# Query and key projections as pairs of half contractions

## The diff under test

Features of `ht` are put in another order: the even ones on partitions 0 to 63, the odd ones on 64 to 127 (the normalised rows are written in that order before they are turned). A projection is now a pair of products with a contraction over 64 partitions each: one of the even inputs, one of the odd ones, both with the 64 weight columns twice. The pair needs both banks at once, and its two matmuls of 512 columns are cut in pieces of 256 that alternate between the halves. The tables of cosines and sines are laid out to match, so that the rest of the rotation is as before. The fourth product moves up beside the third in the order of TensorE and of VectorE. The load of the weight rows is split in two, one half issued by ScalarE, and the tables are loaded in more pieces.

```diff
--- before.py
+++ after.py
@@ -102,9 +102,17 @@
     ("p2", b - 1), ("p3", b - 1), ("n1", b + 1), ("p0", b), ("h2", b - 2), ("p1", b),
     ("n2", b - 1)])
 
+HALF = D // 2
+
+
+def halves(ap):
+
+    return ap.rearrange("p (i two) -> p two i", two=2)
+
+
 Q_USES = in_order(lambda b: [
-    ("p3", b), ("pv", b), ("down", b - 3), ("s0", b - 2), ("p0", b + 1), ("p1", b + 1),
-    ("s1", b - 2), ("p2", b + 1), ("s2", b - 2), ("s3", b - 2)])
+    ("pv", b), ("down", b - 3), ("s0", b - 2), ("p0", b + 1), ("p1", b + 1),
+    ("s1", b - 2), ("p2", b + 1), ("p3", b + 1), ("s2", b - 2), ("s3", b - 2)])
 
 LAYER_NORMS = in_order(lambda b: [(1, b - 1), (0, b + 2)])
 
@@ -144,7 +152,9 @@
         tok = sb("tok", [P, NB, TILES, ROW])
         tab = sb("tab", [P, C_ALL])
         w_v_full = sb("w_v_full", [P, D])
-        w_qk = sb("w_qk", [P, 4, D])
+
+
+        w_qk = sb("w_qk", [P, 2, D])
         w_value = sb("w_value", [P, 2, D])
         w_router = sb("w_router", [P, E])
         w_sgu = sb("w_sgu", [P, 2, F])
@@ -404,19 +414,28 @@
 
         block = ctx.enter_context(nc.Block())
 
+        def load_weight_rows(engine, m):
+
+            for n, w in enumerate((w_q, w_k, w_v)):
+                engine.dma_start(w_rep[m * HALF:(m + 1) * HALF, n],
+                                 w.rearrange("q d h -> q (d h)").unsqueeze(1).broadcast_to([HEAD_D, HEADS // 2, D])
+                                 ).then_inc(s_weights, 16)
+
         @block.sync
         def _(sp):
             sp.dma_start(c_cols[:, :], c.rearrange("b d -> d b"), allow_slow_non_contiguous=True).then_inc(s_cond, 16)
             sp.dma_start(wmod_sb[:, :], wmod).then_inc(s_cond, 16)
             sp.dma_start(tok[:, 0, :, C_BASE:C_BASE + D], x_tok[:, 0]).then_inc(s_x[0], 16)
 
-            for n, w in enumerate((w_q, w_k, w_v)):
-                sp.dma_start(w_rep[:, n],
-                             w.rearrange("q d h -> q (d h)").unsqueeze(1).broadcast_to([HEAD_D, HEADS, D])
-                             ).then_inc(s_weights, 16)
-            sp.dma_start(tab[:, 0:C_COS], table[:, 0:C_COS]).then_inc(s_table, 16)
+            load_weight_rows(sp, 0)
+            rows_2i = table.rearrange("(i two) n -> two i n", two=2)
+            sp.dma_start(tab[:, 0:C_HEAD], table[:, 0:C_HEAD]).then_inc(s_table, 16)
+            sp.dma_start(tab[:, C_HEAD:C_COS], rows_2i[:, :, C_HEAD:C_COS]).then_inc(s_table, 16)
             sp.dma_start(sel_sb[:, :, :], sel).then_inc(s_sel, 16)
-            sp.dma_start(tab[:, C_COS:], table[:, C_COS:]).then_inc(s_angles, 16)
+            sp.dma_start(tab[0:HALF, C_COS:C_REV], rows_2i[0, :, C_COS:C_REV]).then_inc(s_angles, 16)
+            sp.dma_start(tab[HALF:P, C_COS:C_SIN], rows_2i[1, :, C_SIN:C_REV]).then_inc(s_angles, 16)
+            sp.dma_start(tab[HALF:P, C_SIN:C_REV], rows_2i[1, :, C_COS:C_SIN]).then_inc(s_angles, 16)
+            sp.dma_start(tab[:, C_REV:], table[:, C_REV:]).then_inc(s_angles, 16)
             sp.dma_start(w_router[:, :], gate_w).then_inc(s_router, 16)
             for b in range(1, NB):
                 sp.dma_start(tok[:, b, :, C_BASE:C_BASE + D], x_tok[:, b]).then_inc(s_x[1], 16)
@@ -441,7 +460,7 @@
             load_down(0)
             load_down(8)
             sp.wait_ge(rows_full, NB // 2)
-            sp.wait_ge(w_made, 3)
+            sp.wait_ge(w_made, 5)
             sp.wait_ge(blank_kept, 16)
             load_up(E - 8)
 
@@ -508,7 +527,7 @@
                            ).then_inc(ids_made, 1)
             nc.gpsimd.memset(minus_half[:, :], -0.5).then_inc(pool_consts, 1)
             pool.wait_ge(pool_consts, 1)
-            pool.wait_ge(s_table, 16)
+            pool.wait_ge(s_table, 32)
             for made, column in ((ident_b, C_ID), (upper_b, C_UP), (mask_b, C_MASK)):
                 nc.gpsimd.tensor_copy(made[:, :], tab[:, column:column + P]).then_inc(consts_made, 1)
 
@@ -598,8 +617,12 @@
             pe.wait_ge(s_cond, 32)
             pe.wait_ge(c_step, 3)
             for n, part in enumerate((0, 1, 3, 4)):
-                nc.tensor.matmul(BR[:, n * NB:(n + 1) * NB], wmod_sb[:, part * D:(part + 1) * D], c_silu[:, :],
-                                 start=True, stop=True)
+                of_part = wmod_sb[:, part * D:(part + 1) * D]
+                for m in range(2) if n < 2 else ():
+                    nc.tensor.matmul(BR[m * HALF:(m + 1) * HALF, n * NB:(n + 1) * NB], of_part[:, m::2], c_silu[:, :],
+                                     start=True, stop=True)
+                if n >= 2:
+                    nc.tensor.matmul(BR[:, n * NB:(n + 1) * NB], of_part, c_silu[:, :], start=True, stop=True)
             for n, part in enumerate((2, 5)):
                 last = nc.tensor.matmul(BY[0:NB, n * D:(n + 1) * D], c_silu[:, :], wmod_sb[:, part * D:(part + 1) * D],
                                         start=True, stop=True)
@@ -646,8 +669,14 @@
 
                 if n == 0:
                     read_out("n1", b)
-                to, full = product_bank(f"p{n}", b)
-                nc.tensor.matmul(to[:, :], w_qk[:, n], ht[:, b.k % 2], start=True, stop=True).then_inc(full, 1)
+                banks = [product_bank(f"p{2 * n + m}", b) for m in range(2)]
+                for part in range(2):
+                    cols = slice(part * T // 2, (part + 1) * T // 2)
+                    for m, (to, full) in enumerate(banks):
+                        rows = slice(m * HALF, (m + 1) * HALF)
+                        last = nc.tensor.matmul(to[:, cols], w_qk[rows, n], ht[rows, b.k % 2, cols], start=True, stop=True)
+                        if part:
+                            last.then_inc(full, 1)
 
             def project_values(b):
 
@@ -768,8 +797,6 @@
                     route(b + -2)
                 if in_range(b + -1, NB):
                     probs_turned(b + -1, 3)
-                if in_range(b, NB):
-                    project(b, 3)
                 if in_range(b + -1, NB):
                     values(b + -1, 2)
                     values(b + -1, 3)
@@ -789,7 +816,6 @@
                     scores(b, 1)
                 if in_range(b + 1, NB):
                     project(b + 1, 0)
-                    project(b + 1, 1)
                 if in_range(b, NB):
                     scores(b, 2)
                     probs_turned(b, 0)
@@ -800,7 +826,7 @@
                     scores(b, 3)
                     probs_turned(b, 1)
                 if in_range(b + 1, NB):
-                    project(b + 1, 2)
+                    project(b + 1, 1)
                 if in_range(b, NB):
                     values(b, 0)
                 if in_range(b + -2, NB):
@@ -818,7 +844,7 @@
                 pe.wait_ge(consts_made, CONSTS)
 
             gate_rows_of(0)
-            pe.wait_ge(s_table, 16)
+            pe.wait_ge(s_table, 32)
             pe.wait_ge(w_made, 5)
             batches(step, other_gates)
 
@@ -910,6 +936,7 @@
 
         @block.scalar
         def _(act):
+            load_weight_rows(act, 1)
             act.wait_ge(s_cond, 32)
             nc.scalar.activation(c_exp[:, :], c_cols[:, :], ACT.Exp, scale=-1.0).then_inc(c_exp_done, 1)
 
@@ -1122,18 +1149,17 @@
             V.scalar_tensor_tensor(out=g_rows[:, :], in0=g_sign[:, :], scalar=1.0, in1=g_abs[:, :],
                                    op0=ALU.subtract, op1=ALU.mult).then_inc(g_step, 1)
 
-            dve.wait_ge(s_weights, 16 * 3)
-            dve.wait_ge(s_table, 16)
+            dve.wait_ge(s_weights, 16 * 6)
+            dve.wait_ge(s_table, 32)
             head = tab[:, C_HEAD:C_HEAD + D]
-            V.scalar_tensor_tensor(out=w_qk[:, 0], in0=w_rep[:, 0], scalar=GAMMA, in1=head,
-                                   op0=ALU.mult, op1=ALU.mult).then_inc(w_made, 1)
-            V.tensor_tensor(w_qk[:, 2], w_rep[:, 1], head, ALU.mult).then_inc(w_made, 1)
+            for n, scale in ((0, GAMMA), (1, 1.0)):
+                for m in range(2):
+                    rows = slice(m * HALF, (m + 1) * HALF)
+                    V.scalar_tensor_tensor(out=w_qk[rows, n].rearrange("p (twice i) -> p twice i", twice=2),
+                                           in0=halves(w_rep[rows, n])[:, m:m + 1].broadcast_to([HALF, 2, HALF]), scalar=scale,
+                                           in1=halves(head[rows])[:, m:m + 1].broadcast_to([HALF, 2, HALF]),
+                                           op0=ALU.mult, op1=ALU.mult).then_inc(w_made, 1)
             V.tensor_tensor(w_v_full[:, :], w_rep[:, 2], head, ALU.mult).then_inc(w_made, 1)
-
-            dve.wait_ge(w_made, 3)
-            of_pairs = w_qk[:, :, :].rearrange("p (a two) (i h) -> p a two i h", two=2, h=2)
-            for h in range(2):
-                V.tensor_copy(of_pairs[:, :, 1, :, h], of_pairs[:, :, 0, :, 1 - h]).then_inc(w_made, 1)
 
             def normalise(b, n):
                 dve.wait_ge(rstd_done, layer_norm_turn(b, n))
@@ -1146,14 +1172,15 @@
                     bk, before = use_of("n2", b + -1)
                     dve.wait_ge(t_full[bk], before + 1)
```

(10 more changed lines are left out.)

## The program it belongs to

```python
h = layernorm(x) * (1 + ca) + sa            # ca, sa from silu(c) @ wmod, per batch
xh = h.reshape(B, T, 8, 16)
q = einsum('btqh,qdh->btdh', xh, w_q).reshape(B, T, 128)   # k, v alike
# rotation of q and k: pairs of neighbouring features
x1, x2 = q[..., 0::2], q[..., 1::2]
q = stack([x1 * cos - x2 * sin, x1 * sin + x2 * cos], -1).reshape(B, T, 128)
y = softmax(causal(q @ k.T / sqrt(128))) @ v
x = x + ga * y
x = x + gb * (shared_expert(h2) + routed_expert(h2))       # h2: second layernorm, top 1 of 32 experts
```

## The kernel as it stood

| | before |
|---|---|
| median of 3 runs | 277.86 us (276.42 to 278.21) |
| profiled execution, its own time | 277.46 us |
| its span | 275.7 us |
| TensorE matmul busy | 239.1 us (87%), 1514 instructions |
| TensorE weight loads busy | 192.3 us (70%) |
| VectorE busy | 192.4 us (70%) |
| ScalarE busy | 111.2 us (40%) |
| GpSimd busy | 125.1 us (45%) |
| matmuls of the q and k projections (L650) | 64 instructions, 34.7 us |
| products by cosines and sines (L1162) | 32 instructions, 21.7 us |
| the chain that ended last | TensorE 60%, DMA 12%, VectorE 9% |

### Profiler output for the unedited kernel

How to read it: one execution, slowest core, us unless ns; L and a number is a source line. 1 busy time by engine, 2 the same in 40 slices (tenths; PEclk the granted TensorE clock), 3 DMA queues, 4 the chain that set the end, 5 groups by cost and what they waited for, 6 DMA issues and landing times.

```text
span 275.7 us, 5223 instructions
## 1 busy us (share of the span) xinstructions
PE 239.1 (87%) x1514; PEld 192.3 (70%) x1514; DVE 192.4 (70%) x674; ACT 111.2 (40%) x315; POOL 125.1 (45%) x147
## 2 busy tenths in 40 slices
PE   1689999999999999999999876527999999999940
PEld 1435576879779697796888764506999999776730
DVE  2652679899999999998898888360666555755540
ACT  2015545454373444725537133004444443455520
POOL 1331435341324735825263377040457755775570
PEclk9995999999999999999999999555999999999995
DMA  6999999999000110101158044039889898410000
GB/s 158 298 341 334 300 310 349 348 289 315 5 2 1 58 60 29 70 20 58 60 168 253 0 153 164 29 114 294 251 239 276 283 333 298 125 33 9 7 12 1
DMA packets 32535, 44.43 MB, mean 161 GB/s; under 512 B 4141, under 2 KB 27705, under 8 KB 32249
## 3 DMA queue, kind: packets, MB, share of 16 engines
q1 hardware_dynamic: 28920, 35.65, 43.0%
q0 software_dynamic: 3584, 8.42, 8.6%
HBM read 29.14 MB, written 19.11 MB: 175 GB/s over the span
## 4 chain that ended last, share of the span: by engine, by line
PE 60%; DMA 12%; DVE 9%; issue 8%; POOL 5%; ACT 3%; POOLq 0%; SPq 0%; DVEq 0%
PE bank L650 11%; DMA out<-tok 9%; PE bank L739 8%; PE bank L693 7%; PE bank L671 6%; PE bank L751 5%; POOL out L588 4%; PE bank L680 3%; PE bank L864 3%; PE bank L657 3%; PE bank L859 2%; PE bank L711 2%; PE bank L615 2%; PE bank L888 2%; DMA w_gu<-in_L_wmod 1%
## 5 line engine op out<-in xcount | busy, mean ns | idle before, releaser
L588 POOL DMA_INDIRECT out<-tok x48 | 47.3, 985 | 38.2 <-DVE tok L1381 20.7
L542 POOL TENSOR_TENSOR arena<-arena 128x512 f32<-128x512 f32 x16 | 20.3, 1267 | 45.9 <-issue 36.4
L555 POOL DMA_INDIRECT sorted_rows<-tok,pos_all x32 | 32.0, 1000 | 14.3 <-issue 7.6
L1370 DVE TENSOR_TENSOR tok<-tok,bank 128x256 f32<-128x256 f32 x48 | 20.1, 419 | 23.6 <-ACT tok L1060 17.4
L650 PE MATMUL bank<-arena,w_qk 128*128 128x512 f32 x64 | 34.7, 649 | 1.1 <-ACT arena L933 0.9
L859 PE MATMUL bank<-tok,w_gu 128*128 128x128 f32 x256 | 35.6, 285 | 0.0
L739 PE MATMUL bank<-ht,w_sgu 128*128 128x256 f32 x128 | 33.0, 383 | 1.7 <-DVE sh_act_t L1238 1.0
L888 PEld LDWEIGHTS bank<-arena,tok 128*128 128x128 f32 x192 | 26.4, 191 | 10.5 <-issue 9.4
L859 PEld LDWEIGHTS bank<-tok,w_gu 128*128 128x128 f32 x256 | 32.8, 201 | 0.2 <-issue 0.2
L888 PE MATMUL bank<-arena,tok 128*128 128x128 f32 (+1 forms) x192 | 29.7, 277 | 1.9 <-ACT tok L1065 1.1
L1060 ACT ACTIVATE tok<-bank 128x256 f32<-128x256 f32 x48 | 18.4, 383 | 28.2 <-PE bank L859 20.5
(11 more groups left out here) (135 smaller groups left out, 437.3 us busy)
## 6 DMA issues: line engine op xcount, KB each, us to landing
tok<-sorted_rows SPq DMA_DIRECT2D x48, 192.5 KB, 4.0
sorted_rows<-w_gu SPq DMA_DIRECT2D x1, 6352.5 KB, 25.2
w_gu<-in_L_ffn_routed_gate_w SPq DMA_DIRECT2D x4, 1024.0 KB, 13.2
w_gu<-in_L_ffn_routed_up_w SPq DMA_DIRECT2D x4, 1024.0 KB, 12.2
sorted_rows<-sorted_rows SPq DMA_DIRECT2D x16, 192.5 KB
tok<-in_L_attn_x SPq DMA_DIRECT2D x8, 256.0 KB, 5.3
out<-tok POOLq DMA_INDIRECT x48
tab<-in_table SPq DMA_DIRECT2D x1, 528.5 KB, 4.6
```

The costliest lines, as they stand in the source:

```text
L542: nc.gpsimd.tensor_tensor(qkt[:, b.k % 2, m], rope_parts[:, 2 * m], rope_parts[:, 2 * m + 1], ALU.add).then_inc(rot_done, 1)
L555: nc.gpsimd.indirect_dma_start(out=sorted_rows, out_offset=bass.IndirectOffsetOnAxis(ap=pos_all[:, b.k, j:j + 1], axis=0), in_=tok[:, b.k, ...
L588: nc.gpsimd.indirect_dma_start(out=out_rows, out_offset=bass.IndirectOffsetOnAxis(ap=rows_in[:, o.k % RING, C_NUM:C_NUM + 1].bitcast(I32), ...
L1370: V.tensor_tensor(dest, r_silu[:, b.k % 2], RU[b.k % 3][:, F:2 * F], ALU.mult).then_inc(c_act, 1)
```

## Timing with the edit

The edit cost 4.2% of the run time.

The changed kernel takes 289.2 us (288.53 to 291.14, 4 runs) against 277.63 for the kernel before: a ratio of 1.042, 95% interval 1.037 to 1.047. It is slower by 11.6 us, outside the range of the prediction. Some executions fall into a slower state, whatever the kernel, and ratios leave them out: of the kernel before with its first addition later two of four remain, and as the profiled one is not among them, only single instructions of its trace are read.

What follows compares the result with a forecast made beforehand. The prediction took TensorE to bound steady steps, only just ahead of VectorE. It counted nothing won in steady steps and some 3 us at the start, from 277.63 to 275.0 us, range 271.5 to 280.0.

Steps and rivals of the forecast that it cites:

- a steady step would neither win nor lose: Steady steps: up to 1.3 us saved per batch on TensorE, nearly all kept by VectorE, idle 0.52 of 14 us; nothing won.
- the wait for both banks: k pair waits for the shared expert's gated product, ending at 77.51; rotation starts near 78.5 instead of 78.03.
- 0.4 us a batch at worst: If the halves run one after another, only new waits remain: 0.4 us in each of eight batches.
- the halves run side by side: Projection products: neighbouring pieces from different halves overlap, five pieces' time instead of eight; a pair falls from 1.77 to about 1.1 us.
- the first steps would win about 3 us: Early steps, VectorE having room: 2.4 us in the first batch less about 1, plus about 0.8 in each of two filling steps.
- 1 us for the second pair's later start: First batch: about 1 us taken off the 2.4 us saved in its projections, for the pair's later start.
- The side that I named as the slower one: Slower case: halves run one after another, only new waits remain, about 281 us; chance of slower by over 1% 0.20.

## Looking back

### Why the prediction was wrong

**The main cause.** The change is slower because the pair needs both of the two product banks at once, and comes with another order of work on TensorE, VectorE and GpSimd. That order alone, put into the old kernel with its full contractions, old layout and old loads, took 289.7 us, against 277.4 without it and 289.2 for the whole change. In a steady step it makes 19.83 us out of 17.85. That the two totals agree is in part chance: over the seven steps from the first to the eighth attention output the order alone lost 10.9 us and the whole change 8.6, because the halves win some back, but the change loses another 3.1 us before these steps.

**That a steady step would neither win nor lose: wrong, this is the step that failed.** VectorE, with 0.52 us of idle time in 14, was to keep what TensorE saves, and I took the wait for both banks as a shift of about half a microsecond in a rotation's start, 0.4 us a batch at worst. But the wait falls on VectorE, the engine that has no room for it. The k pair (the third and fourth products) cannot start before VectorE has finished the gated product of the shared expert, the one that reads and so frees the second bank, and VectorE has only one reduction left to do before it needs the pair: it stands idle for 0.68 us at the k pair, where it went on at once before. Its rank product takes 1.0 us more besides (next paragraph). From one k pair to the next, 83.08 to 102.33 us, VectorE is busy for 17.91 of 19.25 us, against 17.03 of 17.85 before; the 1.40 us more are the 0.68 of waiting and 0.88 of work, less 0.16 of a wait for TensorE that is gone. The chain stays on VectorE from its reading of the pair to the next gated product. The step after it took 19.78 us, and TensorE was busy 12.47 of 14 us instead of all.

The wait also closes a ring through TensorE. The next product of the shared expert needs a bank of the pair and so waits until VectorE has read the third product: in the old kernel it came 0.40 us after the gated product (77.51 to 77.91), in the changed one 2.03 us after it (82.93 to 84.96). TensorE's whole run behind that leads to VectorE's next gated product. With VectorE's rank product short again this ring sets the step, at 18.96 us.

**Not foreseen: GpSimd's addition falls on VectorE's rank product.** With the third and fourth products read back to back, GpSimd adds them at once, just when VectorE multiplies ranks by the one-hot choice, both operands in SBUF. That product rose from 0.29 to between 1.28 and 1.81 us in five batches. The old kernel with only an addition of GpSimd moved onto it showed 1.38 us and a time 1.9% longer (0.6 to 3.3%, from two executions). The Trainium skill, SBUF — State Buffer, section SBUF: two separate sides, says that a VectorE operation with two SBUF inputs and a GpSimd operation that reads SBUF share one port pair as an exclusive lock; the trace agrees, the product ending 0.14 to 0.17 us after the addition in all five (87.06 and 86.91, for one). But the excess of 6.1 us over the five batches is not what it costs: with the addition put off until after VectorE's next normalisation, the seven steps from the first to the eighth attention output took 121.08 us instead of 123.33, and 114.78 in the old kernel. So 2.25 of the 8.55 us lost there come back (four of the five products were short again), and 6.3 stay, because the ring through TensorE is nearly as long. The shares do not add up: in the old kernel, without the ring, the same hold cost some 5 us of the total (1.7 to 9 by the interval), about its whole excess.

**That the halves run side by side, and a pair falls from 1.77 to about 1.1 us: right.** It measured 1.11. Under the same new order the seven steps took 125.65 us with full contractions and 123.33 with the halves, so 2.3 us were won, all told. What I left out is the passage between matmuls of 128 rows and of 64. With the products made singly, in the old order, the 64-row kernel needed 118.29 us for the seven steps and the same kernel with zero-filled 128 rows 115.19; a product took 1.05 against 0.90 us and the matmuls behind it 1.76 against 1.56, so 0.15 and 0.20 us at the two ends. The Trainium skill, TensorEngine Tiling (Array Packing), Key Properties, says that a change of tiling mode drains TensorE; these rows agree.

**That the first steps would win about 3 us, because VectorE has room there: wrong in sign.** The saving in the products came: the first batch's two pairs took 2.08 us each, where its four products had taken 4.38 and 2.01 us. But I had allowed 1 us for the second pair's later start, and TensorE stood idle for 3.48 us before it. The second pair needs the banks of the first, and VectorE reads them only behind the statistics of batch 1, which start at 18.51 instead of 16.50 us, when the inputs have come. Behind that wait the twelve matmuls of the gate rows took 5.58 us, against 4.03 before, though the granted clock reads 1.00 in that stretch; why they were slower is not shown. Up to the first attention output 3.1 us were lost (41.56 against 38.42). The order alone lost nothing there (38.18), and with the old order the new layout and loads still lost 4.0 us (42.46). That the late inputs are the cause of all 3.1 us is not shown: issuing the angle tables from ScalarE made the issue of the inputs begin 2.35 us earlier, but end no sooner, and they came no earlier.

**The side that I named as the slower one, halves running one after another at about 281 us, did not happen.** The time ended on the slower side by another way: a wait put at 0.4 us, which was 0.68 on VectorE, and a held product that had no price.

### What to carry to other kernels

Before making two products of one that used to take turns in a ring of buffers, write down for every buffer who frees it and who waits for it, and add up the loop: a unit that needs two slots at once puts its own time and its reader's into the wait of everybody else in the ring. Ask first which engine will do the waiting, and how much room it has. Test such an order by itself, in the old arithmetic; here that one run showed the whole loss of the steady steps, though not that of the start. When a reordering moves a GpSimd elementwise operation, look at what VectorE does at that moment: here a product with two SBUF inputs ended only after the addition beside it. And two losses that lie in the same loop are not worth their sum, so measure the step and not only the operation that got shorter.

### What was not expected of the hardware

- A rank product that began at 105.02 us, while GpSimd was still issuing a scatter (104.35 to 105.36) and its addition followed at 105.39, took 1.81 us instead of 0.29 and ended 0.16 us after the addition. The scatter by itself does not hold it: in the kernel with the addition put off, a rank product that began at 104.07, as far into a scatter (103.40 to 104.41), took 0.29. So by the starts in the trace the product came 0.37 us before the addition and still had to wait for it; why is open.
- After the last projections, TensorE's granted clock fell at different points of the same work. In the changed kernel with the later addition, sixteen matmuls of a shared down product took 3.65 us in a stretch granted 0.57 (a mean, near the lower of its two levels of 1.2 and 2.4 GHz), against 2.02 at 1.00 in the changed kernel; in the 4 us from 168 us on TensorE had been busy 2.80 us in the one and 2.85 in the other. A lead of 2.6 us at the eighth attention output was gone after two such products, so totals that differ by 2 us say little about the steps in this kernel. The kernel before, too, had its second such product at 3.77 us, where the changed kernel had 2.04: these 1.7 us are more than the 0.8 that the changed kernel gave back after its last steps.
